# Output projection of two chunks as seven half-size products, FFN in pairs, in alternate iterations

### What is the reference?

```python
x = x + attn(layernorm(x), Wq, Wk, Wv, Wo)
x = x + layernorm(x) @ sign(weight).T

# attn:
q, k, v = (x @ W.T split in 16 heads of 64 for W in (Wq, Wk, Wv))
q, k = phi(rope(q)), phi(rope(k))        # phi(t) = elu(t) + 1
# step t: K_sum += k_t ; KV += k_t v_t^T
# Y_t = (q_t KV) / max(q_t . K_sum, 1e-6)
return Y @ Wo.T
```

### What was edited?

Two chunks' Y (256 rows of 1024) times Wo (1024 x 1024) is written as 2 x 2 blocks: rows of a chunk by halves of the inner dimension, and halves of the inner dimension by halves of the output. The seven-product scheme of Strassen and Winograd takes the place of the eight block products; each block product is 4 matmuls of 128x512. GpSimd makes four combinations of Wo's blocks once (16 subtractions of 128x512); VectorE makes four combinations of Y's blocks for each pair of chunks (128x512 bf16). The sums of products are formed by VectorE as it adds the contents of a bank to x: seven times 128x512 for a pair, four of them from one bank that goes on accumulating between the reads.

The loop now begins at 5 and makes q, k and v of chunk i+1 first to last in iteration i. Even iterations hold the output projection of a pair, odd ones the FFN of a pair (4 halves). The banks are given out anew: q's halves in 3 and 1, k's in 2 and 0. The buffers for x go from 4 to 3, v from 5 to 4, Y to one; the rope tables are loaded in five parts into 16 slots; two of the transposed-layernorm buffers share memory with the weight combinations. The mask stays on VectorE.

```diff
+            def product(b, lhs, rhs, start, stop):
+                for k in range(4):
+                    m = pe.matmul(bank(b), lhs[:, k, :], rhs[:, k, :], start=(start and k == 0),
+                                  stop=(stop and k == 3), skip_group_check=True)
+                m.then_inc(p_wo, 1)
+            def wo_first_five(p):
+                a, b, c = wo_banks(p)            # (0, 2, 1)
...
+                product(a, A0[:, 0:4], B11, True, False)
...
+                pe.wait_ge(v_S, 4 * p + 1)
+                product(b, Ssb[:, 0], T1, True, False)
...
+                product(c, A0[:, 4:8], B21, True, True)
+                pe.wait_ge(v_res1, 7 * p + 1)
...
+                product(a, Ssb[:, 1], T2, False, False)
+                pe.wait_ge(v_res1, 7 * p + 2)
+                pe.wait_ge(v_S, 4 * p + 4)
+                product(b, Ssb[:, 2], B22, False, True)
+            def wo_sixth(p):
+                pe.wait_ge(v_res1, 7 * p + 4)
+                product(wo_banks(p)[0], YT[(2 * p + 1) % 4][:, 0:4], T3, False, False)
+            def wo_seventh(p):
...
+                pe.wait_ge(v_res1, 7 * p + 6)
+                product(wo_banks(p)[0], YT[(2 * p + 1) % 4][:, 4:8], T4, False, True)
 
             for i in ITER:                       # TensorE
+                n = i + 1
+                p = (i - 4) // 2
+                if i % 2 == 0:
+                    wo_first_five(p)
...
+                    proj_half(3, lnT(n), wq, 0, p_q)
+                    wo_sixth(p)
+                    pe.wait_ge(v_res1, 7 * p + 3)
+                    proj_half(1, lnT(n), wq, 1, p_q)
+                    wo_seventh(p)
+                    pe.wait_ge(v_res1, 7 * p + 5)
+                    proj_half(2, lnT(n), wk, 0, p_k)
+                    pe.wait_ge(v_res1, 7 * p + 7)
+                    proj_half(0, lnT(n), wk, 1, p_k)
                 else:
...
+                        ffn_half(i - 7, 0)
...
+                        ffn_half(i - 7, 1)
...
+                        ffn_half(i - 6, 0)
+                        pe.wait_ge(v_res2, 2 * (i - 7) + 1)
+                        ffn_half(i - 6, 1)
...
-                wo_proj(i - 5, a_A, 4 * (i - 1) + 1)
-                    ffn(i - 7, a_A, 4 * (i - 1) + 3)

             for i in ITER:                       # VectorE
-                ln_stats(i + 1, i - 6)
-                rope(i)
-                divide(i - 2)
-                causal(i - 1)
-                residual1(i - 5)
-                feature(i)
-                if has(i - 7):
-                    residual2(i - 7)
+                divisor(i - 2)
+                if i % 2 == 0:
+                    wo_result(p, 0)
+                    wo_result(p, 1)
+                    wo_result(p, 2)
+                    feature(i)
+                    wo_result(p, 3)
+                    quotient(i - 2)
+                    wo_result(p, 4)
+                    wo_result(p, 5)
+                    clear(i - 2)
+                    causal(i - 1)
+                    if has(i + 2):
+                        first_moments(i + 2)
+                    wo_result(p, 6)
+                    second_moments(i - 4)
+                    aggregate(STEP2[i - 4])
+                else:
...
+                    ln_moments(STEP2[i - 4])
+                    sums(p + 1)
+                rope_turned(i + 1)
+                ln_bias(STEP2[i - 4])
+                rope_own(i + 1)
+                rope_parts(i + 1)

+            def sums(p):                         # four of 128x512, bf16
...
+                ve.tensor_tensor(out=Ssb[:, 0], in0=A1[:, 0:4], in1=A1[:, 4:8],
+                                 op=ALU.add).then_inc(v_S, 1)
...
+            def combine_wo():                    # GpSimd, once
+                for a in range(WS):
+                    gp.wait_ge(s_w["wo"][a], 16)
+                combine(T3, B22, B12)
+                gp.wait_ge(g_T, 4)
+                combine(T1, B12, B11)
+                gp.wait_ge(g_T, 8)
+                gp.wait_ge(p_v, qk_done(3))
+                combine(T2, B22, T1)
+                gp.wait_ge(g_T, 12)
+                combine(T4, B21, T2)
```

More of the change, by code:

```diff
@@ L21 @@
 P0 = 3
-I0 = 6
-TE = 4
-TF = 10
+I0 = 5
+TAB_FROM = [0, 4, 10, 16, 24]
+TR = 16
 WS = 4
-NX, NR = 4, 4
-NV = 5
+NX, NR = 3, 4
+NV = 4
 def bank_of(h):
@@ L68, in has, with first_before, second_before @@
     return 0 <= c < N
+STEPS = ([(c, -1) for c in range(7)] + [(-1, 0), (7, 1)] + [(c, c - 6) for c in range(8, N)]
+         + [(-1, c) for c in range(N - 6, N)])
+STEP1 = {c1: s for s, (c1, _) in enumerate(STEPS) if c1 >= 0}
+STEP2 = {c2: s for s, (_, c2) in enumerate(STEPS) if c2 >= 0}
+def first_before(s):
+    return sum(c1 >= 0 for c1, _ in STEPS[:s])
+def second_before(s):
+    return sum(c2 >= 0 for _, c2 in STEPS[:s])
 def build_program():
@@ L131, in build_program @@
         s_w = {n: [sem(f"ld_{n}{a}") for a in range(WS)] for n in ("wq", "wk", "wv", "wo", "wf")}
-        s_t = {n: sem(f"ld_{n}") for n in ("tabC0", "tabS0", "tabC1", "tabS1", "tabC2", "tabS2", "mask", "ident")}
+        s_t = {n: sem(f"ld_{n}") for n in ("mask", "ident")}
+        s_tC, s_tS = [[sem(f"ld_tab{n}{g}") for g in range(5)] for n in "CS"]
         s_x0 = [sem(f"ld_x0{i}") for i in range(NR)]
@@ L263, in first_slice @@
                         for k in (2 * a, 2 * a + 1):
-                            m = pe.matmul(bank(2 * c + half), ln1T[c][:, k, :],
+                            m = pe.matmul(bank(2 * c + half), lnT(c)[:, k, :],
                                           w[:, k * D + half * 512:k * D + half * 512 + 512],
@@ L470, in _ @@
                 pe.wait_ge(s_w["wo"][a], 16)
-            wo_proj(0, a_A, 13)
+            wo_first_five(0)
             pe.wait_ge(v_y, 2 * (3))
-            for half in range(2):
-                proj_half(4 + half, ln1T[1], wv, half, p_v)
+            proj_half(4, ln1T[1], wv, 0, p_v)
+            wo_sixth(0)
             update_ready(3)
@@ new lines, in _ @@
+                pe.wait_ge(v_y, 2 * (i - 1))
+                proj_half(4, lnT(n), wv, 0, p_v)
+                pe.wait_ge(a_q, qk_done(n))
+                update_ready(i - 1)
+                scores_ready(i)
+                masked(i - 1)
+                proj_half(5, lnT(n), wv, 1, p_v)
+                pe.wait_ge(a_k, qk_done(n))
+                update(i - 1)
+                scores(i)
+                pe.wait_ge(a_v, v_done(n))
+                from_state(i - 1)
+                from_chunk(i - 1)
@@ L548, in _ @@
             pe.wait_ge(v_clr, N - 1)
-            pe.wait_ge(v_mask, N)
+            masked(N - 1)
             from_state(N - 1)
             from_chunk(N - 1)
[L552 to L558, removed]
-            pe.wait_ge(*landed2(N - 1))
[L560 to L564, removed]
+            wo_sixth(L - 1)
+            pe.wait_ge(v_res1, 7 * (L - 1) + 3)
+            ffn_half(N - 6, 1)
+            wo_seventh(L - 1)
+            pe.wait_ge(*landed2(N - 5))
+            pe.wait_ge(v_res1, 7 * (L - 1) + 5)
+            ffn_half(N - 5, 0)
+            pe.wait_ge(v_res1, 7 * (L - 1) + 7)
+            ffn_half(N - 5, 1)
+            wo_first_five(L)
+            wo_sixth(L)
+            pe.wait_ge(*landed2(N - 4))
+            pe.wait_ge(v_res2, 2 * (N - 5) + 2)
+            ffn_half(N - 4, 0)
+            wo_seventh(L)
+            ffn_half(N - 4, 1)
+            pe.wait_ge(*landed2(N - 3))
+            ffn_half(N - 3, 0)
+            ffn_half(N - 3, 1)
+            pe.wait_ge(*landed2(N - 2))
+            ffn_half(N - 2, 0)
+            pe.wait_ge(v_res2, 2 * (N - 4) + 1)
+            ffn_half(N - 2, 1)
+            pe.wait_ge(*landed2(N - 1))
+            pe.wait_ge(v_res2, 2 * (N - 4) + 2)
+            ffn_half(N - 1, 0)
+            pe.wait_ge(v_res2, 2 * (N - 3) + 1)
+            pe.wait_ge(v_res1, 7 * L + 3)
+            for b, cs in zip((2, 3), LAST_COLS[1:]):
                 for k in range(8):
@@ L602, in divide, with clear, first_moments, second_moments @@
                     op=ALU.mult).then_inc(v_y, 1)
[L603 to L625, removed]
+            def clear(c):
+                ve.wait_ge(v_y, 2 * c + 2)
+                ve.memset(kvb[:, 0:130], 0.0).then_inc(v_clr, 1)
+            def divide(c):
+                divisor(c)
+                quotient(c)
+                clear(c)
+            def first_moments(c1):
+                nonlocal n_bn
+                if c1 < NR:
+                    ve.wait_ge(s_x0[c1], 16)
+                else:
+                    ve.wait_ge(s_x[c1 % NX], 16 * ((c1 - NR) // NX + 1))
+                for half in range(2):
+                    ve.bn_stats(bn[:, 6 * half:6 * half + 6],
+                                x_first(c1)[:, half * 512:half * 512 + 512]).then_inc(v_bn, 1)
+                    n_bn += 1
+            def second_moments(c2):
+                nonlocal n_bn
+                ve.wait_ge(v_res1, 7 * (c2 // 2) + (7 if c2 % 2 else 5))
+                for half in range(2):
```

(217 more changed lines are left out.)

426 lines of the change are left out of this document (212 added, 214 removed).

### What did one profiled run look like?

One profiled execution on the slowest core, in us unless ns is written; L12 is line 12 of the kernel. 1 busy time (PEld: TensorE's weight loads), 2 busy tenths in 40 slices (PEclk: granted clock), 3 DMA queues, 4 the chain that ended last, 5 costly groups with the idle time before them and its releaser, 6 DMA issues.

```text
span 645.9 us, 14005 instructions; the slowest of 8 cores (639.7 to 645.9 us)
## 1 busy us (share of the span) xinstructions
PE 624.5 (97%) x4587; PEld 307.7 (48%) x4653; DVE 450.1 (70%) x775; ACT 362.0 (56%) x606; POOL 57.9 (9%) x105
## 2 busy tenths in 40 slices
PE   6999897999999999999999999999999999999997
PEld 2444443444444444444444444445444444444443
DVE  3476686588666768766667866677876666876675
ACT  4567776855664455565455566446556545555321
POOL 9000010000000000000000000000000000000000
PEclk9999999999999999999999999999999999999999
DMA  8999999567667666657768756865666875564556
GB/s 178 185 187 177 199 155 132 111 134 184 153 158 164 143 136 147 166 149 162 179 132 127 166 148 154 156 161 136 147 159 152 165 163 123 107 124 123 131 102 192
DMA packets 179078, 97.98 MB, mean 152 GB/s; under 512 B 161856, under 2 KB 162496, under 8 KB 179008
## 3 DMA queue, kind: packets, MB, share of 16 engines
q1 hardware_dynamic: 161904, 44.13, 39.7%
q0 software_dynamic: 17104, 52.96, 31.9%
HBM read 51.18 MB, written 16.78 MB: 105 GB/s over the span
## 4 chain that ended last, share of the span: by engine, by line
PE 84%; DMA 7%; ACT 3%; issue 3%; DVE 2%; SPq 0%; POOL 0%; DVEq 0%; ACTq 0%; POOLq 0%
PE R L219 74%; PE R L264 5%; DMA kT<-phi 4%; ACT Asb L984 2%; DMA wq<-wqT 2%; PE R L289 2%; PE R L318 2%; DMA lnAT<-lnA 1%; PE R L341 1%; PE R L330 1%; ACT vaug L949 0%; PE R L233 0%; DVE phi L736 0%; PE R L333 0%; PE R L566 0%
## 5 line engine op out<-in xcount | busy, mean ns | idle before, releaser
L219 PE MATMUL R<-wo,YT 128*128 128x512 bf16 x484 | 109.5, 379 | 1.7 <-ACT Asb L984 0.3
L219 PE MATMUL R<-wv,lnAT 128*128 128x512 bf16 x463 | 106.6, 383 | 3.6 <-DMA kT<-phi 3.6
L932 ACT CAST qk<-R 128x512 bf16<-128x512 f32 x64 | 36.7, 591 | 125.2 <-PE R L219 125.2
L219 PE MATMUL R<-wk,lnAT 128*128 128x512 bf16 x439 | 103.6, 379 | 2.0 <-ACT Asb L984 0.7
L219 PE MATMUL R<-wq,lnAT 128*128 128x512 bf16 x461 | 104.4, 379 | 0.9 <-DVE lnAT L753 0.7
L219 PE MATMUL R<-wf,lnBT 128*128 128x512 bf16 x446 | 101.0, 379 | 0.1
L686 DVE TENSOR_TENSOR rot<-qk,tabS_s 128x2048 bf16<-128x2048 bf16 (+1 forms) x36 | 39.8, 1106 | 71.2 <-ACT qk L940 70.8
L219 PEld LDWEIGHTS R<-wv,lnAT 128*128 128x128 bf16 x464 | 45.6, 99 | 59.5 <-issue 5.7
L219 PEld LDWEIGHTS R<-wo,YT 128*128 128x128 bf16 x512 | 48.2, 98 | 54.0 <-issue 0.2
L949 ACT CAST vaug<-R 128x512 bf16<-128x512 f32 x64 | 37.1, 592 | 61.9 <-PE R L219 61.8
L219 PEld LDWEIGHTS R<-wk,lnAT 128*128 128x128 bf16 x464 | 45.3, 98 | 55.1 <-issue 0.6
(11 more groups left out here) (81 smaller groups left out, 653.9 us busy)
## 6 DMA issues: line engine op xcount, KB each, us to landing
xs<-x POOLq DMA_DIRECT2D x28, 512.0 KB, 5.7
out<-xr POOLq DMA_DIRECT2D x28, 512.0 KB, 3.2
xr<-x POOLq DMA_DIRECT2D x25, 512.0 KB, 4.9
wq<-wqT POOLq DMA_DIRECT2D x4, 512.0 KB, 15.3
wk<-wkT POOLq DMA_DIRECT2D x4, 512.0 KB, 26.7
wv<-wvT POOLq DMA_DIRECT2D x4, 512.0 KB, 36.5
wo<-woT POOLq DMA_DIRECT2D x4, 512.0 KB, 50.9
wf<-wfT POOLq DMA_DIRECT2D x4, 512.0 KB, 34.1
```

The costliest lines, as they stand in the source:

```text
L219: m = pe.matmul(bank(b), lhs[:, k, :], w[:, k * D + half * 512:k * D + half * 512 + 512], start=(k == 0), stop=(k == 7))
L932: ac.copy(qk[c % 3][:, half * 512:half * 512 + 512], bank(b + half)).then_inc(a_q, 1)
```

### How fast was the old version?

| what | value |
|---|---|
| time, median of 3 runs | 646.65 us (646.23 to 647.76) |
| the profiled execution | 647.59 us, span of its slowest core 645.9 us |
| TensorE matmul busy | 624.5 us, 97% of the span |
| VectorE busy | 450.1 us, 70% |
| ScalarE busy | 362.0 us, 56% |
| GpSimd busy | 57.9 us, 9% |
| chain that ended last | PE 84%, DMA 7%, ACT 3%, issue 3%, DVE 2% |
| granted TensorE clock, mean of each core | 0.992 to 1.000 |
| matmul busy from 0 to 100 us | 88.60 us |
| matmul busy from 200 to 500 us | 298.36 us of 300 |
| matmul busy from 580 to 646 us | 62.23 us of 66 |

### What did the forecast say?

TensorE was taken to set the time in mid run: 13.8 us of matmuls saved, less some 6 us of waiting, leaves 7 to 8 us, with start and end together zero. Forecast 639.0 us, range 634.0 to 647.0 us.

### Did it help?

The kernel now needs 2.6% more time.

The changed kernel takes 662.99 us (median of 4 runs, 662.57 to 664.80) against 646.44 us for the kernel before in the same comparison: the ratio is 1.0262, 95% interval 1.0233 to 1.0291. It is slower by some 17 us. The prediction was 639.0 us, 634.0 to 647.0. In some executions of any kernel the cores of one die run at a lower granted clock and take longer, and the ratios here leave such runs out: the kernel with both edits of the start had one (691.72 us), which counts in its median of 661.01 us and not in its ratio, and its other three runs took 659.29 to 662.28.

A forecast was written before the change was run, and what follows sets the result against it.

The forecast's parts named there:

- The change removes 13.8 us of matmuls, all on the path: TensorE, mid run: 4 of 32 matmuls fewer per pair of chunks, 0.86 us, or 13.8 us over 16 pairs.
- VectorE rises to 15.5 us of 18.7 and does not become the limit: VectorE, mid run: added residual additions and sums cost 3.5 us a pair, 1.7 us an iteration, on top of 13.77 us.
- k's second half waits 0.4 us a pair for the seventh result, 6 us in all: Even iterations: TensorE needs bank 0 at 11.2 us, VectorE frees it at about 11.6 us; some 6 us in all.
- The other side that was named: Accumulating bank: each read makes TensorE wait, 1.2 us a pair, plus 2 us at the ends, 654 us; slower had chance 0.13.
- The start and the end together are zero: Both ends of the run: a shrinking start wait, possibly late GpSimd subtractions and a longer end chain taken together as zero.
- the longer chain at the end: End of the run: the pair makes a longer chain of results and layernorms; no separate size given.
- a 3.56 us wait that would shrink: Start of the run: the 3.56 us wait for k's transpose may shrink, filled by the pair's extra products.

The follow-up runs named there:

- the kernel with both edits of the start: Changed kernel without GpSimd's combinations of Wo's blocks (other products, same shapes) and with v's second half evicted before chunk 7's layernorm: 661.01 us, ratio 1.0202.

### Why was the prediction wrong?

**The main cause.** The change is two things: a new order of the work (pairs of chunks in alternate iterations, q, k and v made one iteration ahead) with new banks and fewer buffers, and the seven products. With the order alone and eight products the kernel took 670.08 us, 3.3% more than the kernel before (interval 3.1 to 3.5%); with the old buffers for x and Y given back, 666.58 us, 2.8% more. The seven products on top of the order and the new buffers bring the 3.3% down to 2.6%, 662.99 us. TensorE loses the time mainly at the two ends of the run, where it stands while VectorE, ScalarE and the transposes prepare the next chunk. Beyond the matmuls moved, the changed kernel loses 15.6 us from the start to the attention scores of chunk 6 (148 us) and 11.8 us from the scores of chunk 30 to the end (the last 56 us), against 13.8 us of matmuls saved in the whole run. The order alone loses 8.6 and 9.5 us there, and 4.8 us between.

**"The change removes 13.8 us of matmuls, all on the path": right in mid run.** There an undisturbed pair took 37.53 us instead of 38.29, 0.76 of the 0.86 us.

**"VectorE rises to 15.5 us of 18.7 and does not become the limit": right in mid run.** It works 15.35 us in an even iteration of 18.31 us. The four sums took 0.42 us each, where 0.35 was estimated.

**"k's second half waits 0.4 us a pair for the seventh result, 6 us in all": too large.** TensorE stood in no such wait in the undisturbed iterations. The mid run lost 3.3 us, of which 2.1 us is idle time of TensorE, part of it where a result waited for x: on the slowest core VectorE stood 2.3 us once for the load of x, whose buffer is stored only behind a pair's FFN, TensorE then waited 1.4 us for the result, and that iteration took 20.61 us instead of 18.32. The other side that was named, a wait at each read of the accumulating bank and 654 us, did not come either. The time was on that other side, but for another reason.

**"The start and the end together are zero": this step failed.** They cost 27.4 us, more than the whole error of 24 us, as the mid run lost 3.3 us where 6 us had been reckoned. I had named GpSimd's subtractions and the longer chain at the end, and set them against a 3.56 us wait that would shrink, without reckoning any of them; the cost of the order itself I had not named. What the runs show of the start:

- The order takes 8.6 us there with eight products. By the order of the program the first pair needs two chunks' Y before the loop has begun, and the chunks' phi, masks and layernorms then queue behind it on VectorE and ScalarE; this reading is argued, not tested. Giving back the fourth buffer for x and the second for Y gained 3.3 us of it.
- The seven products take 7.0 us more. Leaving out GpSimd's 16 subtractions gained only 0.9 us although they slow VectorE; evicting v before a layernorm and a sign operation gained 3.1 us; both together 4.4 us.
- TensorE's clock falls to 1.2 GHz behind the longest waits (3.24 us and 4.71 us), so these cost more than their length.

And of the end, where 11.8 us are lost, 9.5 with the order alone: the last iteration has 32 matmuls of FFN and no q, k and v, so TensorE is through in 6.9 us, while phi of chunk 31 is still made and transposed. It stood 4.88 us. Taking this wait alone away from the changed kernel, with the last chunk's scores made from the q and k of the chunk before it, gained nothing (666.57 us, ratio 1.0285 against 1.0262), since the eviction of the scores behind a layernorm and the load of x took its place at once. With the order alone and the old buffers, taking that wait away in the same manner and evicting the scores first shortened the end from 55.5 to 49.6 us, and the kernel from 666.58 to 660.33 us (ratio 1.0276 to 1.0207). The two edits were not taken apart there.

Not shown: how much of the start's 8.6 us is the first pair's need of two Y and how much the projections one iteration ahead; they were not taken apart. Nor was it tested which of the products' own chains costs the 7.0 us that they add at the start; the 4.4 us above need not all lie in them. What the traces do show is the kind of the loss: of the 30.7 us in all, 21.7 us are added idle time of TensorE (10.1 at the start, 2.1 in mid run, 9.5 at the end) and, worked out from the matmul time at 1.2 GHz, some 6 us are the lower clock.

### What carries over to other kernels?

A saving in each iteration is small against what a new order can cost once at the start and once at the end, so these two stretches are reckoned wait by wait from the timeline, as the mid run is. In a kernel where one engine is 99% busy in mid run and the saving is 2%, a change that makes chunks wait for each other, or moves work an iteration ahead, has to be measured with the order alone first. And where several chains end within a few us of each other, taking one away shows nothing; the next ones have to be named from the trace and taken away with it.

### What did the runs show of the hardware?

- VectorE's 128x2048 bf16 operations with two SBUF inputs took 1.98 to 2.17 us from 77 to 91 us, while GpSimd subtracted 128x512 bf16 tiles, and 1.22 us with GpSimd's work left out. GpSimd's subtractions took 1.14 us at the least and 2.13 us at the most. VectorE's quotient, which reads PSUM, took 1.09 us with and without GpSimd's work. The Trainium skill, page SBUF — State Buffer, section "SBUF: two separate sides", says that the two engines take a shared port pair as an exclusive lock for a whole instruction, where VectorE has two SBUF inputs and GpSimd reads SBUF; these durations agree with it. That it cost the kernel almost nothing (0.9 us by the scores of chunk 6) was the surprise.
- TensorE ran at the full 2.4 GHz up to its waits of 3 to 5 us, and then at 1.2 GHz: four matmuls of 128x512 took 1.90 us behind the waits of 3.24 and of 4.88 us, and 1.03 us elsewhere. In the stretch with the first of them the granted clock is 0.66:

```profile
90.00:100.00 10.00, 6.40 (x75) 3.49 (x75) 9.52 (x16) 3.50 (x9) 8.04 (x8) 0.66 0.49 108
```

  The Trainium skill, page TensorE: Matmul & The Clock Gate, section "What's actually happening", calls the throttled state the default that activity releases; the rows agree. A shorter wait can do as well: with v evicted first, TensorE waited 1.76 us at 127 us, the second four matmuls behind it took 1.91 us, and the granted clock from 126 to 131 us was 0.83.
- A load and a store of x took longer with the new order: 6.1 and 4.8 us to landing (medians) against 4.9 and 3.2 before, with the same bytes but two stores and two loads close together (with the order alone 6.2 and 4.6 us). That the closeness is the reason was not tested.
